# A residual ring of four kept in SBUF, the first half's normalisation moved into the next stage, and weights' low parts on VectorE

### Which function is being tuned?

```python
x = x + _L0_attn_ref(_layernorm(x), ...)             # a scan over 16 chunks of 64 tokens
x = x + _L0_xattn_ref(_layernorm(x), ctx, ctx, mask, ...)   # cross attention
x = x + _L0_ffn_ref(_layernorm(x), ...)              # gated feed-forward
# in cross attention:
qh, kh, vh = proj(q, W_q, b_q), proj(k, W_k, b_k), proj(v, W_v, b_v)
scores = einsum('bhqd,bhkd->bhqk', qh, kh) / sqrt(D_K)
```

### What does the change do?

The scan's ring xs grows from two to four buffers at a fixed place, and its last four tiles (4 to 7) stay there; cross attention reads them as xin, with no load from DRAM. The semaphores of the stores outlive the scan: it no longer waits for the last stores, and cross attention waits for them before it overwrites a tile and before it reads x1 back. The normalisation of xh moves from the end of the scan to VectorE's first work in cross attention. TensorE starts with two key products, and the first half's transposes come behind them; the list has a third key product ahead of the first query product. The low parts of the query and value weights are formed by VectorE in place of GpSimd.

```diff
@@ scan_attention
-        xs = sb("xs", [P, 2, DIM])
+        XS = xs.shape[1]
...
-                wait(sp, x1_stored[k % 2], 16 * (k // 2))
-                sp.dma_start(xs[:, k % 2, :], x[k * P:(k + 1) * P, :]).then_inc(x_in[k % 2], 16)
+                wait(sp, x1_stored[k % XS], 16 * (k // XS))
+                sp.dma_start(xs[:, k % XS, :], x[k * P:(k + 1) * P, :]).then_inc(x_in[k % XS], 16)
...
             sp.wait_ge(mask_in, 16)
-            for r in range(2):
-                sp.wait_ge(x1_stored[r], 16 * (TILES // 2))
...
             residual(TILES - 1)
+            dve.wait_ge(x1_set, TILES)
             dve.wait_ge(rstd_set, 1)
-            for u in range(XT):
-                i = dve.tensor_scalar(xh[:, u, :], xh[:, u, :], mean[:, u:u + 1], rstd[:, u:u + 1], ALU.subtract, ALU.mult)
-            i.then_inc(xn_set, 1)
-            dve.wait_ge(xn_set, 1)
@@ cross_attention_and_gate
-    PRODUCTS = ([("k", 0, 0), ("k", 0, 1), ("q", 0, 0)] + [("k", t, h) for t in range(1, NTILE) for h in range(NG)]
-                + [("q", 0, 1)] + [("v", i, 0) for i in range(KB)] + [("q", t, h) for t in range(1, NTILE) for h in range(NG)])
+    PRODUCTS = ([("k", 0, 0), ("k", 0, 1), ("k", 1, 0), ("q", 0, 0)]
+                + [("k", t, h) for t in range(1, NTILE) for h in range(NG)][1:] + [("q", 0, 1)] + [("v", i, 0) for i in range(KB)] + [("q", t, h) for t in range(1, NTILE) for h in range(NG)])
...
-            sp.dma_start(xin[:, :, :], x1[0, QH:S, :].rearrange("(u p) d -> p u d", p=P)).then_inc(x_in, 16)
...
-            stores(range(3))
+            stores(range(4))
             load_keys(0, first_in)
             load_queries(0, 0, first_in)
-            stores(range(3, 10))
+            stores(range(4, 10))
...
+            for stored_tile in x1_stored:
+                sp.wait_ge(stored_tile, 16 * NG)
...
@@ gpsimd
-            pool.tensor_tensor(wq_lo[:, :, :], wq_s[:, :, :], wq_hi[:, :, :].bitcast(F32), ALU.subtract).then_inc(wq_set, 1)
             low_parts(range(3))
             pool.wait_ge(consts_set, 2)
             norm_scale(0)
-            pool.tensor_tensor(wv_lo[:, :, :], wv_s[:, :, :], wv_hi[:, :, :].bitcast(F32), ALU.subtract).then_inc(wv_set, 1)
@@ vector
                 dve.wait_ge(rstd_set, 1)
                 for u in range(TT):
+                    dve.wait_ge(x1_stored[u], 16 * NG)
...
+            def first_normalised():
+                for u in range(TT):
+                    i = dve.tensor_scalar(xh[:, u, :], xh[:, u, :], xh_mean[:, u:u + 1], xh_rstd[:, u:u + 1],
+                                          ALU.subtract, ALU.mult)
+                i.then_inc(xn_set, 1)
+
+            def projection_weights_lo(of, parts, done):
+                dve.tensor_tensor(parts[1][:, :, :], of[:, :, :], parts[0][:, :, :].bitcast(F32), ALU.subtract
+                                  ).then_inc(done, 1)
...
+            first_normalised()
             dve.memset(neg_max[:, :, :], 0.0).then_inc(max_clear, 1)
             dve.tensor_scalar(mask_f[:, :], mask_s[:, :], 0.0, None, ALU.not_equal).then_inc(mask_set, 1)
+            projection_weights_lo(wq_s, wq_parts, wq_set)
             dve.wait_ge(mask_set, 1)
-            dve.tensor_scalar(rows_s[mrows, :], mask_f[mrows, :], neg_mval[mrows, :], mval[mrows, :],
-                              ALU.mult, ALU.add).then_inc(rows_set, 1)
-            transposed_lo(range(TT))
...
+                if i == 0:
+                    dve.tensor_scalar(rows_s[mrows, :], mask_f[mrows, :], neg_mval[mrows, :], mval[mrows, :],
+                                      ALU.mult, ALU.add).then_inc(rows_set, 1)
                 if i == 1:
-                    dve.wait_ge(x_in, 16)
+                    transposed_lo(range(TT))
+                if i == 2:
                     moments_set(0, lambda u: xin[:, u, :])
+                if i == SECOND_HALF_AT:
+                    projection_weights_lo(wv_s, wv_parts, wv_set)
@@ scalar
-            transposed(range(TT))
             for i, (kind, _, _) in enumerate(PRODUCTS):
+                if i == 2:
+                    transposed(range(TT))
@@ tensor
-            pe.wait_ge(consts_set, 2)
-            transposes(range(TT))
             units = [0, 0]
             for i in range(len(PRODUCTS)):
+                if i == 2:
+                    transposes(range(TT))
```

More of the change, by code:

```diff
@@ L363, in scan_attention @@
 def scan_attention(nc, kq_all, v_all, decay, rate, wst, wout, states_in, wo, x, x1, ahead, ahead_from, ahead_in,
-                   ident, ctx_parts, wk_parts, wv_parts, wq_parts, xh, mask, mask_s, mval, neg_mval, masks_of):
+                   ident, ctx_parts, wk_parts, wv_parts, wq_parts, xh, xs, x1_stored, mean, rstd, mask, mask_s, mval,
+                   neg_mval, masks_of):
     S, DIM = x.shape
@@ L390, in scan_attention @@
         o_s = sb("o_s", [P, OB, NJ, 2 * CH])
-        xs = sb("xs", [P, 2, DIM])
+        XS = xs.shape[1]
         XT = TILES // 2
         stats, moments = sb("stats", [P, XT, 6]), sb("moments", [P, 5, XT])
-        mean, var_eps, rstd, neghalf = (sb(n, [P, XT]) for n in ("mean", "var_eps", "rstd", "neghalf"))
+        var_eps, neghalf = (sb(n, [P, XT]) for n in ("var_eps", "neghalf"))
         za, grad, out = psum("za", 2, 512), psum("grad", 2, 512), psum("out", 2, 512)
@@ L414, in scan_attention @@
         wo_in, parts_hi, parts_set = sem("wo_in"), sem("parts_hi"), sem("parts_set")
-        xh_in, stats_set, ln_chain, rstd_set, xn_set = (sem(n) for n in ("xh_in", "stats_set", "ln_chain", "rstd_set", "xn_set"))
+        xh_in, stats_set, ln_chain, rstd_set = (sem(n) for n in ("xh_in", "stats_set", "ln_chain", "rstd_set"))
         mask_in, mval_set = sem("mask_in"), sem("mval_set")
         y_mm, x1_set = sem("y_mm"), sem("x1_set")
-        x_in, x1_stored = [sem(f"x_in{r}") for r in range(2)], [sem(f"x1_stored{r}") for r in range(2)]
+        x_in = [sem(f"x_in{r}") for r in range(XS)]
         block = ex.enter_context(nc.Block())
@@ L461, in load_wo @@
                     sp.dma_start(wo_s[half, i, :, :], rows[q, s ^ g, g]).then_inc(wo_in, 16)
-            load_x(0)
-            load_x(1)
+            for k in range(XS):
+                load_x(k)
             for i in range(WO_PARTS):
@@ L470, in _ @@
                 sp.wait_ge(x1_set, k + 1)
-                sp.dma_start(x1[k * P:(k + 1) * P, :], xs[:, k % 2, :]).then_inc(x1_stored[k % 2], 16)
-                if k + 2 < TILES:
-                    load_x(k + 2)
+                sp.dma_start(x1[k * P:(k + 1) * P, :], xs[:, k % XS, :]).then_inc(x1_stored[k % XS], 16)
+                if k and k + XS - 1 < TILES:
+                    load_x(k + XS - 1)
                 if k == XT:
                     sp.wait_ge(o_mm, NQ * 3 * NCH // 4)
-                    for r in range(2):
-                        sp.wait_ge(x1_stored[r], 16 * XT // 2)
+                    for r in range(XS):
+                        sp.wait_ge(x1_stored[r], 16)
                     sp.dma_start(xh[:, :, :], x1[0:XT * P, :].rearrange("(u p) d -> p u d", p=P)).then_inc(xh_in, 16)
@@ L590, in residual @@
             def residual(k):
-                dve.wait_ge(x_in[k % 2], 16 * (k // 2) + 16)
+                dve.wait_ge(x_in[k % XS], 16 * (k // XS) + 16)
                 dve.wait_ge(y_mm, k + 1)
-                dve.tensor_tensor(xs[:, k % 2, :], y_bank(k), xs[:, k % 2, :], ALU.add).then_inc(x1_set, 1)
+                dve.tensor_tensor(xs[:, k % XS, :], y_bank(k), xs[:, k % XS, :], ALU.add).then_inc(x1_set, 1)
             for c in range(NCH + 1):
@@ L846, in _, with cross_attention_and_gate @@
                 projection(n)
-def cross_attention_and_gate(nc, place, ident, mval, neg_mval, x1, xh, mask_s, ahead, ctx_parts, wk_parts, wv_parts, wq_parts, bq, bk, bv, q_hi, q_lo, k_hi, k_lo, m_rows,
+def cross_attention_and_gate(nc, place, ident, mval, neg_mval, x1, xh, xin, x1_stored, xh_mean, xh_rstd, mask_s, ahead,
+                             ctx_parts, wk_parts, wv_parts, wq_parts, bq, bk, bv, q_hi, q_lo, k_hi, k_lo, m_rows,
                              wo, bo, gw1, gb1, tw, early, early_in, gate, gate_from, gate_in, xnt_hi, xnt_lo, x2t, hs):
@@ L906, in cross_attention_and_gate @@
         pt = at("pt", 26624, [P, 4, HT, 512])
-        xin = at("xin", 38912, [P, TT, DIM])
         xnt_in_hi, xnt_in_lo = at("xnt_in_hi", 40960, [P, KT, S], F32R), at("xnt_in_lo", 36864, [P, TILES, KT, P], F32R)
@@ L925, in cross_attention_and_gate @@
         relu = at("relu", 44544, [P, 512])
-        first = 52224 + P + 16
+        first = 52224 + P + 32
         def small(name, shape, dt=F32):
@@ L941, in cross_attention_and_gate @@
         consts_set = sem("consts_set")
-        consts_in, others_in, x_in = sem("consts_in"), sem("others_in"), sem("x_in")
+        consts_in, others_in = sem("consts_in"), sem("others_in")
         stats_set, ln_chain, rstd_set, xn_set = sem("stats_set"), sem("ln_chain"), sem("rstd_set"), sem("xn_set")
@@ L1413, in relus @@
```

(21 more changed lines are left out.)

### What did one profiled run look like?

One profiled execution on the slowest core, in us unless ns is written; L12 is line 12 of the kernel. 1 busy time (PEld: TensorE's weight loads), 2 busy tenths in 40 slices (PEclk: granted clock), 3 DMA queues, 4 the chain that ended last, 5 costly groups with the idle time before them and its releaser, 6 DMA issues. The chain is left out here.

```text
span 915.3 us, 15981 instructions; the slowest of 8 cores (906.1 to 915.3 us)
## 1 busy us (share of the span) xinstructions
PE 825.9 (90%) x6324; PEld 536.1 (59%) x6324; DVE 620.0 (68%) x1029; ACT 348.0 (38%) x620; POOL 321.5 (35%) x195
## 2 busy tenths in 40 slices
PE   4999999678888887899989999999899856999997
PEld 3777888455555554788634444444345745666664
DVE  6423400578888878856655877777656539999993
ACT  3232322233333336210555666776664212121211
POOL 3131220355555544520454766776862000000000
PEclk9999999789999998999998999999999977999999
DMA  8211100730000032680950500503003649999941
GB/s 202 68 47 47 46 1 1 217 131 15 27 25 26 24 97 71 152 239 1 233 121 1 127 15 2 132 2 126 15 1 156 249 177 350 341 341 350 341 175 47
DMA packets 30601, 108.48 MB, mean 119 GB/s; under 512 B 7616, under 2 KB 8000, under 8 KB 28480
## 3 DMA queue, kind: packets, MB, share of 16 engines
q1 hardware_dynamic: 30528, 107.47, 37.3%
HBM read 95.53 MB, written 11.67 MB: 117 GB/s over the span
## 5 line engine op out<-in xcount | busy, mean ns | idle before, releaser
L1192 DVE TENSOR_REDUCE c_neg_max<-c_ps_max 128x1 f32<-128x1024 f32 x128 | 150.4, 1216 | 60.2 <-PE c_ps_max L1528 59.6
L1432 ACT ACTIVATE c_pt<-c_ps_s 128x512 f32<-128x512 f32 x256 | 150.0, 597 | 82.5 <-PE c_ps_s L1503 70.8
L1133 POOL TENSOR_TENSOR c_pt_pair<-c_pt 128x2048 f32<-128x2048 f32 x31 | 146.5, 4727 | 61.5 <-ACT c_pt L1432 61.5
L1503 PE MATMUL c_ps_s<-c_qs,c_ks 100*128 100x512 f32 x256 | 109.4, 445 | 4.6 <-ACT c_pt L1432 2.7
L1503 PEld LDWEIGHTS c_ps_s<-c_qs,c_ks 100*128 100x128 f32 x256 | 47.0, 191 | 89.7 <-ACT c_pt L1432 79.9
L1756 DVE SCALAR_TENSOR_TENSOR tw<-tw,f_g 128x512 f32<-128x512 f32 x128 | 96.0, 750 | 0.3
L1528 PE MATMUL c_ps_max<-c_ks,c_qs 98*128 98x512 f32 x256 | 80.3, 403 | 1.2 <-DMA c_qs<-c_rows 1.2
L314 PE MATMUL t_bank<-t_xnt_hi,t_w_hi 128*128 128x512 f32 x192 | 76.5, 399 | 3.6 <-DVE kq L260 2.1
L314 PE MATMUL t_bank<-t_xnt_lo,t_w_hi 128*128 128x512 f32 x192 | 76.0, 396 | 0.0
L314 PE MATMUL t_bank<-t_xnt_hi,t_w_lo 128*128 128x512 f32 x192 | 75.9, 396 | 0.0
L1833 PE MATMUL f_bank<-xnt_hi,f_w_hi 128*128 128x512 f32 x128 | 56.2, 439 | 15.0 <-DVE f_w_lo L1770 15.0
(11 more groups left out here) (286 smaller groups left out, 1555.8 us busy)
## 6 DMA issues: line engine op xcount, KB each, us to landing
tw<-in_tw SPq DMA_DIRECT2D x16, 3456.0 KB, 17.6
t_stage<-in_wqkv SPq DMA_DIRECT2D x12, 512.0 KB, 3.7
c_ks<-k_hi SPq DMA_DIRECT2D x8, 512.0 KB, 8.6
c_qs<-q_hi SPq DMA_DIRECT2D x16, 256.0 KB, 5.4
t_xin<-in_x SPq DMA_DIRECT2D x4, 512.0 KB, 8.2
a_xs<-in_x SPq DMA_DIRECT2D x8, 256.0 KB, 2.7
a_wo_s<-in_wo SPq DMA_DIRECT2D x8, 256.0 KB, 6.8
ahead<-in_ctx_t SPq DMA_DIRECT2D x1, 2048.0 KB, 14.0
```

What stands on the lines that cost most here:

```text
L1133: pool.tensor_tensor(pt_pair[:, n % 2, :, :], pt[:, (i - 1) % 4, :, :], pt[:, i % 4, :, :], ALU.add).then_inc(pair_set, 1)
L1192: dve.tensor_reduce(neg_max[:, g % 2, u:u + 1], ps_max[u % 2][:, :, :].rearrange("p t n -> p (t n)"), AX.X, ALU.max, negate=True).then_inc ...
L1432: act.activation(pt[:, i % 4, h, :], ps_s[h % 2][:, :], ACT.Exp, scale=SCALE).then_inc(exp_set, 1)
L1503: pe.matmul(ps_s[h % 2][:, :], ks[t % KSLOTS][0:ROWS, h, kb * P:(kb + 1) * P], qs[t % QSLOTS][0:ROWS, h, half * QH:(half + 1) * QH], start ...
```

### How fast was the old version?

| | us |
|---|---|
| time, median of 3 runs | 927.19 (926.13 to 930.49) |
| profiled execution, own time | 917.48 |
| its span on the slowest core | 915.3 |
| TensorE matmul busy | 825.9 (90%) |
| VectorE busy | 620.0 (68%) |
| ScalarE busy | 348.0 (38%) |
| GpSimd busy | 321.5 (35%) |

### Faster or slower?

Change in run time: -0.8%.

The changed kernel took 919.5 us (median of 6 runs, 918.71 to 920.63), the kernel before beside it 927.8 us (6 runs). The ratio is 0.992, with a 95% interval of 0.9896 to 0.9944: 5.2 to 9.6 us faster. Timed again in a later session it took 914.18 us beside 921.2 us (medians); the ratio there is 0.9904 (0.983 to 0.9978). In some executions part of the cores run at a lower clock and the time is some per cent longer; the ratios leave these out, but one of the kernel before in the later session (931.08 us) and one of experiment 2 (931.73 us) are still in them. Without the first, the later session has means of 913.9 us (4 executions) and 920.4 us (7), a ratio of 0.993 (0.9915 to 0.9943), 6.5 us.

The account below looks back on a forecast made before the run. Around the hand-over from scan to cross attention everything was taken to wait for TensorE. The terms 1.9 + 2.9 + 2.85 - 0.5, about 7.2 us, took 927.2 to 920.0 us, range 916 to 924.5; 922.9 if the clock falls.

Parts of the forecast that it names:

- The direction: Whole kernel: faster by over 0.5% at chance 0.74, within 0.5% at 0.22, slower at 0.04.
- the range: Whole kernel: measured time expected between 916 and 924.5 us.
- the four terms: Around the hand-over: earlier start 1.9 us, clock 2.9 us, second half's wait 2.85 us, less 0.5 us new waiting.
- The term for the clock: First half's transposes and products after the hand-over: shorter stop mostly keeps the clock up, 2.9 us back, at 0.65.
- The wait ahead of the second half's transposes: TensorE's 2.85 us wait for VectorE's normalisations goes, as both weight subtractions join them in VectorE's order.
- The earlier start: Scan's hand-over to cross attention: normalisation and store landing leave it, so TensorE's work starts 1.9 us earlier, near 360.1.
- The new wait ahead of the first query product: Ahead of the first query product: 0.5 us of new waiting charged for VectorE's added subtractions and the bias load.
- The way to slower: Ahead of first evacuations: loaded VectorE makes TensorE wait twice for 3 us or more, clock falls, near 930 us.

Follow-up runs that it names:

- experiment 2: The changed kernel with both subtractions for the weights' low parts back on GpSimd; ratio to the kernel before 1.0034 (1.0003 to 1.0065).

### Why was the prediction right, and where one term was wrong?

The forecast was 920.0 us, and 919.5 us were measured. The direction, the range and two of the four terms held. The term for the clock missed.

**Main cause.** In the kernel before, GpSimd's subtraction for the value weights' low part (4.60 us) ran at the same time as VectorE's normalisation of the second half, and TensorE stood 2.85 us for it. With nothing but the two weight subtractions put back on GpSimd, the changed kernel's time rose to 1.0034 of the kernel before (1.0025 without one execution in which two cores ran at a clock of 0.94), from 0.992 and 0.9904 in its two timings: without this part nothing is gained. The stretch from the last residual addition to the first exponential was 86.2 us with it and 92.9 us without, a difference of 6.7 us. Put alone into the kernel before, this part gave 3.7 us (ratio 0.996). What stood in VectorE's way is seen in the times of the four normalisations, the shortest, median and longest in ns, with GpSimd's subtraction beside them (before, core 4) and without it (after, core 4, the first half's):

```profile
L1169 DVE TENSOR_SCALAR c_xin<-c_xin,c_mean,c_rstd x4: 534/1009/4814, 378.9 to 385.5; 128x512 f32<-128x512 f32 x4
```

```profile
L1171 DVE TENSOR_SCALAR xh<-xh,xh_mean,xh_rstd x4: 540/540/545, 360.2 to 361.6; 128x512 f32<-128x512 f32 x4
```

The four are not all slowed. The first takes 4.81 us: it began 0.07 us after GpSimd's subtraction (378.90 and 378.83 us) and ended 0.28 us after it. The second takes 1.48 us, beside GpSimd's next subtraction of 1.44 us; the last two take 0.53 and 0.54 us. With the subtractions back on GpSimd it was the second of the first half's normalisations that took 4.80 us on core 0, the one that began (360.52 us) after GpSimd's subtraction had (360.38 us), and the one before it, begun at 360.06 us, took 0.55 us. Single instructions were held up as a whole; the two engines did not share at a lower rate. The Trainium skill (SBUF — State Buffer, section "Who interferes with whom") says that VectorE in a mode that uses both of its ports, which it says this operation can enter, contends with GpSimd for a shared pair of ports, that whichever issues first keeps the pair for the whole instruction, and that the other "fully blocks". The traces agree with that: the instruction that began second was the one held. The lock itself is seen in no row here.

**The wait ahead of the second half's transposes (2.85 us, forecast to go).** It went: the normalisations took 2.88 us on core 4, and TensorE had no idle time there. The 0.96 us that they still take over 1.92 us, all of it in the first of the four (1.50 us), fall beside a GpSimd subtraction of 1.29 us for the keys' parts.

**The earlier start (1.9 us, forecast).** It came as said: TensorE's first work began 2.2 us after the start of the last residual addition and not 4.1 us after it. With the first half's normalisation and the wait for the stores put back into the scan, it was 4.0 us, the stretch to the first exponential was 2.5 us longer than changed, and the ratio to the kernel before was 0.9961. That is no better than the two subtractions moved alone (0.996), so the ring, the missing load and the new order of products gave nothing beyond what the earlier start made of them. What was not said in the forecast is that this gain depends on the other part: with the subtractions on GpSimd, the moved normalisation collided as well (6.17 us in place of 1.92 us), and with the start 1.9 us earlier the first exponential still came 1.5 us later than in the kernel before (92.9 and 91.4 us after the last residual addition).

**The clock (2.9 us, forecast to come back whole): the step that failed.** The forecast read one core, on which the clock was at 1.2 GHz for 6.8 us after falling 3.4 us into the stop, and expected mostly no fall after a stop of 2.3 us. Both readings held for that core and not for the rest. Six of the eight cores lost half of the 6.8 us. The windows from 360 to 370 us of cores 0 and 4 in the trace before, in this order:

```profile
360.00:370.00 10.00, 8.48 (x39) 7.57 (x40) 8.63 (x9) 2.39 (x4) 5.16 (x3) 0.83 0.44 137
...
360.00:370.00 10.00, 7.93 (x31) 7.04 (x32) 8.60 (x9) 2.39 (x4) 5.13 (x3) 0.66 0.44 141
```

A mean of 0.83 over 10 us is 3.4 us at half speed, 0.66 is 6.8 us. And the fall did not come at one distance from the start of the stop. With the same stop of 4.2 us it came 2.6 us into it on core 5 of the kernel before and 5.1 us after its start, when TensorE was working again, on core 7 (core 5, then two windows of core 7):

```profile
354.00:358.00 4.00, 1.26 (x3) 0.19 (x2) 3.79 (x6) 0.04 (x1) 2.14 (x1) 0.98 0.17 66
...
354.00:358.00 4.00, 0.64 (x2) 0.00 (x0) 3.26 (x6) 0.00 (x0) 1.52 (x1) 1.00 0.17 66
358.00:362.00 4.00, 3.13 (x18) 3.04 (x19) 3.19 (x3) 1.93 (x4) 3.15 (x3) 0.72 0.45 152
```

TensorE's busy time puts the starts of the stops at 355.26 and 354.64 us, the clock's means put the falls at 357.8 and 359.8 us. So after a stop of only 2.3 us the clock still fell to 1.2 GHz, 2.1 to 3.5 us after the stop's start, on five of eight cores in one trace of the changed kernel and on four of eight in the other. (In the first of these traces the granted clock was also 0.81 for 3.5 to 15 us around the hand-over on four cores, on some from before the stop.) What a fall costs shows in the second of these traces: from the last residual addition to the second half's transposes the four cores without one needed 21.4 to 21.5 us, the four with one 22.3 to 22.4 us. By an estimate from the 3.4 us at half speed a fall would cost 1.7 us; it is 0.9 us, because the cores at full clock had to wait 0.7 to 0.8 us for VectorE ahead of the first query product. From all this the sum in the stretches is 1.9 + 2.9 + about 0.5 for the clock less the new waits = 5.3 us, where the forecast had 1.9 + 2.85 + 2.4 = 7.2 us. The Trainium skill (TensorE: Matmul & The Clock Gate, section "What's actually happening") says that the place where the clock changes varies from run to run of the same kernel. The traces agree, and show it from core to core of one execution as well.

**The new wait ahead of the first query product (0.5 us, charged).** It exists where the clock stays up: 0.7 to 0.8 us on four cores in the second trace, none on core 4 in the first, where TensorE was slower.

**The sum and the measured time.** The timings give 8.3 us (medians 927.8 and 919.5 us) and, in the later session, 6.5 us (means 920.4 and 913.9 us without executions at a lower clock); the stretches give 5.3 us. The intervals, 5.2 to 9.6 us and 5.2 to 7.8 us, hold 5.3 us barely. So the forecast's 7.2 us came close to the timed gain partly by luck: its clock term was 1.9 us too high, and 1 to 3 us that it did not count stand against that. Where they come from stays open. From the last exponential to feed-forward every kernel took 61.0 to 62.2 us, so they are not there; the block from the first to the last exponential takes from 239.6 to 248.5 us on different cores of the same kernels, and the last residual addition begins anywhere from 353 to 361 us, too much to find them in either. Part of the 8.3 us may also belong to the first session, in which both kernels were slower (927.8 and 919.5 us, against 920.4 and 913.9 us). The pair of profiled executions shows no gain (917.48 and 919.46 us), since feed-forward took a median of 157.1 us in that of the changed kernel, with a granted clock of 0.81 for 15 to 41 us of it, and 152.0 us in its second. With the same feed-forward code and the hand-over put back it took 151.9 us, so the change did not cause it; what lowered the clock is not settled.

**The way to slower**, VectorE loaded with more work than it can do beside the key products, did not come about: it did the two subtractions in 2.28 us each where GpSimd had needed 4.97 and 4.60 us.

### What carries over to other kernels?

When one of several equal VectorE instructions takes many times as long as its neighbours, look at what GpSimd runs in that moment before counting the work; here the held instruction made TensorE stand for 2.85 us, and the two subtractions moved to VectorE made it wait 0.8 us at most. A move that starts work earlier is worth testing together with what that work will meet: without the moved subtractions the rest of this change was 0.2 to 0.3% slower than the kernel before, and with them its early start was worth 2.5 us. Read the price and the place of the clock's fall from all cores, and count none of it back on the strength of one.

### What did the runs show of the hardware?

- GpSimd is held up too, the other way round. In the changed kernel its subtraction for a key's low part took 2.61 us when it began during VectorE's subtraction of the value weights (385.57 to 387.85 us), and 1.29 us otherwise (core 4 after):

```profile
386.40 2.61 POOL L1113 TENSOR_TENSOR c_qk_lo<-c_qk_f,c_qk_hi 128x512 fp32r<-128x512 f32 x1 [2.44 <-ACT c_qk_hi L1372]
...
389.26 1.29 POOL L1113 TENSOR_TENSOR c_qk_lo<-c_qk_f,c_qk_hi 128x512 fp32r<-128x512 f32 x1 [0.25 <-ACT c_qk_hi L1372]
```

- An instruction over only 4 partitions is held just as long: the mask rows took 4.91 us beside GpSimd's subtraction in the kernel before and 0.82 us in the changed one (core 4 before, then after):

```profile
362.84 4.91 DVE L1223 TENSOR_SCALAR c_rows<-c_mask_f,neg_mval,mval 4x1024 fp32r<-4x1024 f32 x1
```

```profile
365.81 0.82 DVE L1242 TENSOR_SCALAR c_rows<-c_mask_f,neg_mval,mval 4x1024 fp32r<-4x1024 f32 x1
```

- A stop of TensorE of 2.3 us let the clock fall to 1.2 GHz on some cores and not on others of the same execution. A stop of 2.85 us did so on two of eight cores of the kernel before; there the stretch from the second half's transposes to VectorE's first maximum took 18.0 us and not 16.3 us. With one and the same stop of 4.2 us the fall came 2.6 to 5.1 us after its start.
- The granted clock can also stand at 0.81 while TensorE is busy without a break: in the first trace of the changed kernel for 15 to 45 us on each of the eight cores, most of it in feed-forward, and there for 152 to 159 us on two cores of one die in three other executions of this study.
